# Eight attention sequences on one core: the weighted sums of two steps in one block, with tasks, buffers and small operations moved around it

**Trace summary.** One profiled execution on the slowest core, in us unless ns is written; L12 is line 12 of the kernel. 1 busy time (PEld: TensorE's weight loads), 2 busy tenths in 40 slices (PEclk: granted clock), 3 DMA queues, 4 the chain that ended last, 5 costly groups with the idle time before them and its releaser, 6 DMA issues.

```text
span 801.3 us, 12395 instructions
## 1 busy us (share of the span) xinstructions
PE 784.0 (98%) x4260; PEld 538.7 (67%) x4260; DVE 519.2 (65%) x929; ACT 442.9 (55%) x853; POOL 385.7 (48%) x298
## 2 busy tenths in 40 slices
PE   7999999999999999999999999999999999999997
PEld 4655555655655655655655654579888898988987
DVE  6798878778778778778778775673433425343242
ACT  3267677577677677677677686742413224242331
POOL 3574664764764764764764741463341422334111
PEclk9899999999999999999999999999999999999999
DMA  5702423323323223223223234001010101101010
GB/s 188 195 5 90 102 68 115 78 68 116 76 68 119 73 68 118 74 68 94 71 68 97 69 89 166 19 16 40 2 34 0 33 0 33 33 0 33 0 33 27
DMA packets 44976, 52.99 MB, mean 66 GB/s; under 512 B 14328, under 2 KB 26424, under 8 KB 44928
## 3 DMA queue, kind: packets, MB, share of 16 engines
q1 hardware_dynamic: 43648, 51.75, 21.8%
q10 hardware_dynamic: 1280, 0.62, 0.3%
HBM read 16.39 MB, written 4.47 MB: 26 GB/s over the span
## 4 chain that ended last, share of the span: by engine, by line
PE 90%; DVE 5%; DMA 2%; POOL 1%; ACT 1%; SPq 1%; issue 0%; POOLq 0%; DVEq 0%; ACTq 0%
PE ps L509 29%; PE ps L626 17%; PE ps L535 15%; PE ps L618 14%; PE ps L690 11%; DVE maxima L979 2%; PE ps L515 2%; DMA w_raw<-w2t 1%; DVE rope_s L1002 1%; DVE trig L1001 1%; DVE kv L1008 1%; DMA stack<-parts 0%; PE ps L554 0%; PE ps L575 0%; DMA x<-x_in 0%
## 5 line engine op out<-in xcount | busy, mean ns | idle before, releaser
L979 DVE TENSOR_REDUCE maxima<-ps 128x1 f32<-128x512 f32 x512 | 319.7, 681 | 73.1 <-PE ps L618 72.7
L767 ACT ACTIVATE probs<-ps 128x512 f32<-128x512 f32 x512 | 271.9, 607 | 110.6 <-PE ps L626 110.5
L626 PE MATMUL ps<-stack 97*128 97x512 f32 x512 | 215.0, 424 | 1.1 <-ACT probs L767 1.1
L618 PE MATMUL ps<-stack 96*128 96x512 f32 x512 | 207.8, 406 | 3.9 <-DVE maxima L979 2.2
L626 PEld LDWEIGHTS ps<-stack 97*128 97x128 f32 x512 | 96.2, 189 | 127.4 <-ACT probs L767 75.0
L535 PE MATMUL ps<-probs,v_ones 128*32 128x512 f32 x1024 | 136.4, 605 | 0.0
L825 ACT ACTIVATE silu_sb<-ps 128x512 f32<-128x512 f32 x64 | 38.3, 598 | 161.9 <-PE ps L509 161.9
L1116 POOL CAST stack<-rope_rows 48x4096 fp32r<-48x4096 f32 (+1 forms) x32 | 113.3, 3552 | 18.2 <-DMA rope_rows<-r_hi 18.0
L618 PEld LDWEIGHTS ps<-stack 96*128 96x128 f32 x512 | 97.8, 191 | 29.7 <-DVE maxima L979 11.3
L1038 DVE TENSOR_TENSOR hid<-ps,silu_sb 128x512 f32<-128x512 f32 x64 | 44.2, 690 | 97.2 <-PE ps L509 90.2
L509 PE MATMUL ps<-h_hi,w_hi 128*128 128x512 f32 x256 | 80.9, 397 | 0.0
(11 more groups left out here) (122 smaller groups left out, 982.6 us busy)
## 6 DMA issues: line engine op xcount, KB each, us to landing
stack<-parts SPq DMA_DIRECT2D x190, 128.0 KB, 2.7
x<-x_in SPq DMA_DIRECT2D x8, 512.0 KB, 4.0
attn<-pv_sb SPq DMA_DIRECT2D x32, 128.0 KB
inv<-inv_dram SPq DMA_DIRECT2D x16, 256.0 KB
out<-x SPq DMA_DIRECT2D x7, 512.0 KB, 3.1
gate_now<-gates_dram SPq DMA_DIRECT2D x16, 128.0 KB, 3.7
wmod_sb<-wmod SPq DMA_DIRECT2D x1, 1024.0 KB, 8.1
w_raw<-w2t SPq DMA_DIRECT2D x1, 1024.0 KB, 5.8
```

What stands on the lines that cost most here:

```text
L618: nc.tensor.matmul(ps[:, MAXB + max_turn[at], :], stack[mg][0:MROW, 0, j, qt * P:(qt + 1) * P], stack[mg][0:MROW, 1, j, :], start=True, st ...
L626: nc.tensor.matmul(ps[:, SCB + sc_turn[at], :], stack[g][0:MROW + 1, 1, j, kt * P:(kt + 1) * P], stack[g][0:MROW + 1, 0, j, :], start=True ...
L767: nc.scalar.activation(probs[:, s % 2, j, :], ps[:, SCB + sc_turn[J * s + j], :], ACT.Exp, scale=SCALE).then_inc(exp_done, 1)
L979: nc.vector.tensor_reduce(out=maxima[mg % 2][:, TT * j + qt:TT * j + qt + 1], in_=ps[:, MAXB + max_turn[at], :], axis=AX.X, op=ALU.max).th ...
```

**Old kernel.**

| what | value |
|---|---|
| time, median of 3 runs | 804.76 us (802.29 to 805.13) |
| time of the profiled execution | 803.13 us |
| its span | 801.3 us |
| PE busy | 784.0 us (98%), 4260 instructions |
| DVE busy | 519.2 us (65%) |
| ACT busy | 442.9 us (55%) |
| POOL busy | 385.7 us (48%) |
| chain that ended last | PE 90%, DVE 5%, DMA 2% |

**Task.**

```python
h = _layernorm(x) * (1 + ca) + sa
x = x + ga * attention(h)            # ga, gb: magnitude at least 0.25
h = _layernorm(x) * (1 + cb) + sb
x = x + gb * ffn(h)                  # W2 @ fwht(silu(W1 h) * (W3 h))

def attention(x):
    kv_latent = x @ w_kv_down
    k_c, v_c = kv_latent @ w_kv_up_k, kv_latent @ w_kv_up_v      # 16 heads
    q_c = x @ w_q_down @ w_q_up
    q, k = [q_c, rope(x @ w_q_rope)], [k_c, rope(x @ w_k_rope)]
    attn = softmax(q @ k.T / sqrt(2 * HEAD_DIM))
    return (attn @ v_c) @ w_out
```

**Patch.**

- The weighted sums of steps s-2 and s-1 are made together in the block of every even step s; the odd steps have none. In the last body this holds up to step 10, from 11 on each step has its own. The exponentials get a third buffer, `probs_c`.
- The tasks get places: at the head of a step, in the block ahead of the weighted sums, behind them, or at the step's end. In the steady bodies the long tasks (q, kvrope, out and some short ones) stand in odd steps, short ones (transposes of maxima, k1, hT0) in even steps behind the sums.
- DVE's reading of q, k (the low parts) and of two of the three pieces of kvrope comes at given tiles of a later step (`READ_AT`) or one tile later.
- The modulated h (hT0, hT1) of the sequence after the next is made in steps 12 and 15 of a body instead of steps 0 and 1 of the body after. So FIRST makes those of sequence 1 too, LAST none, and the statistics move.
- The guard of the gates goes from DVE to GpSimd, and `y_gated` gets a buffer of its own.

The diff, cut to its core ("..." marks what is left out):

```diff
...
+        probs_c = sb("probs_c", [P, J, S])
...
-        y_gated = h_raw[:, :, :].rearrange("p a (t d) -> p (a t) d", d=D)
+        y_gated = sb("y_gated", [P, TT, D])[:, :, :]
...
+        *stack, probs_ab, parts, v_ones = layer(
+            *((f"stack{g}", [P, 2, J, S], f32r) for g in range(NG)), ("probs_ab", [P, 2, J, S], f32),
...
+        probs_of = lambda n, s: (probs_ab[:, 0, :, :], probs_ab[:, 1, :, :], probs_c[:, :, :])[(STEPS * n + s) % 3]
...
-        TASKS = [
-            (0, "hT0", "ln"), (1, "hT1", "ln"), (2, "maxT1", "cur"), (3, "kvrope", "nxt"),
-            (4, "q0", "nxt"), (5, "k0", "nxt"), (6, "maxT2", "cur"), (7, "v0", "nxt"), (7, "fw0", "ffn"),
-            (8, "q1", "nxt"), (8, "fw1", "ffn"), (9, "k1", "nxt"), (9, "fw2", "ffn"), (10, "maxT3", "cur"),
-            (11, "out0", "prev"), (12, "out1", "prev"), (13, "v1", "nxt"), (13, "fw3", "ffn"),
-            (14, "maxT0", "nxt"),
+        AT_HEAD, AT_BLOCK, PAST_BLOCK, AT_END = range(4)
+        FIRST, SECOND = ("open", "nxt", "ln"), ("cur", "nxt", "ln")
+        MIDDLE, LAST = ("prev", "cur", "nxt", "ln"), ("prev", "cur", "ffn")
+        OPENING = [
+            (0, AT_BLOCK, "in0", "open"), (1, AT_BLOCK, "in1", "open"), (3, AT_BLOCK, "kvrope", "nxt"),
+            (4, AT_BLOCK, "q0", "nxt"), (5, AT_BLOCK, "k0", "nxt"), (7, AT_BLOCK, "v0", "nxt"), (8, AT_BLOCK, "q1", "nxt"),
+            (9, AT_BLOCK, "k1", "nxt"), (13, AT_BLOCK, "v1", "nxt"), (13, AT_END, "hT0", "ln"),
+            (14, AT_HEAD, "hT1", "ln"), (14, AT_BLOCK, "maxT0", "nxt"),
         ]
-        FIRST, SECOND = ("ln", "nxt"), ("cur", "ln", "nxt")
-        MIDDLE, LAST = ("prev", "cur", "ln", "nxt"), ("prev", "cur", "ln", "ffn")
+        STEADY = [
+            (1, AT_BLOCK, "q0", "nxt"), (2, PAST_BLOCK, "maxT1", "cur"), (3, AT_BLOCK, "kvrope", "nxt"),
+            (5, AT_BLOCK, "k0", "nxt"), (6, PAST_BLOCK, "maxT2", "cur"), (7, AT_BLOCK, "q1", "nxt"),
+            (8, PAST_BLOCK, "k1", "nxt"), (9, AT_BLOCK, "v0", "nxt"), (10, PAST_BLOCK, "maxT3", "cur"),
+            (11, AT_BLOCK, "out0", "prev"), (12, PAST_BLOCK, "hT0", "ln"), (13, AT_BLOCK, "out1", "prev"),
+            (14, PAST_BLOCK, "maxT0", "nxt"), (15, AT_HEAD, "v1", "nxt"), (15, AT_BLOCK, "hT1", "ln"),
+        ]
+        CLOSING = [
+            (2, AT_BLOCK, "maxT1", "cur"), (6, AT_BLOCK, "maxT2", "cur"), (7, AT_BLOCK, "fw0", "ffn"),
+            (8, AT_BLOCK, "fw1", "ffn"), (9, AT_BLOCK, "fw2", "ffn"), (10, AT_BLOCK, "maxT3", "cur"),
+            (11, AT_BLOCK, "out0", "prev"), (12, AT_BLOCK, "out1", "prev"), (13, AT_BLOCK, "fw3", "ffn"),
+        ]
+
+        def tasks_of(kinds):
+
+            return [t for t in {FIRST: OPENING, LAST: CLOSING}.get(kinds, STEADY) if t[3] in kinds]
...
-        NORMALISE_AT = [(7, 0), (7, 2), (8, 0), (8, 2), (11, 0)]
+        READ_AT = {(2, 0): "q0", (6, 2): "k0", (8, 0): "q1", (8, 3): "k1"}
+        AGGREGATE_AT = (8, 2)
+        SINGLE_FROM = 10
+        STATS_FIRST = {(7, 0): 0, (7, 2): 1, (8, 0): 2, (8, 2): 3}
+        AGGREGATE_FIRST = (8, 3)
...
-                                            probs[:, s % 2, j, :], start=pt == 0, stop=pt == TT - 1)
+                                            probs_of(b, s)[:, j, :], start=pt == 0, stop=pt == TT - 1)
...
                 elif name[0] == "q":
+                    wait(pe, h_hi_done, DT * (k.b + 2))
+                    wait(pe, h_lo_done, DT * (k.b + 2))
...
+                        if (j, tile) == (0, max_tile):
+                            for name in k.at(s, AT_HEAD):
+                                task(k, name)
                         if (j, tile) == (2, score_tile):
-                            for name in k.at(s):
+                            for name in k.at(s, AT_BLOCK):
                                 task(k, name)
-                            if s > 0 and k.cur:
+                            if s > 0 and s % 2 == 0 and k.cur and not (k.ffn and s > SINGLE_FROM):
+                                prob_v(k.b, s - 2)
+                                prob_v(k.b, s - 1)
+                            if k.ffn and s > SINGLE_FROM:
                                 prob_v(k.b, s - 1)
                             if s == 0 and k.prev:
+                                prob_v(k.b - 1, STEPS - 2)
                                 prob_v(k.b - 1, STEPS - 1)
+                        if (j, tile) == (2, score_tile):
+                            for name in k.at(s, PAST_BLOCK):
+                                task(k, name)
...
+                                pe.wait_ge(mod_sb, 4)
+                            nc.tensor.matmul(ps[:, bank, :], wkr_hi[:, 0, :], flat(wq_hi[:, :, :]), start=True, stop=True)
+                    for name in k.at(s, AT_END):
+                        task(k, name)
...
-                        if s in (1, 2) and j == 0 and k.kinds != FIRST:
-                            h_hi_part(k.b + 1, s - 1)
+                        if (s, j) == (0, 0) and k.prev:
+                            h_hi_part(k.b + 1, 1)
+                        if (s, j) == (13, 0) and k.ln and k.kinds != FIRST:
+                            h_hi_part(k.b + 2, 0)
...
-                        if j == J // 2:
-                            for name in k.at(s):
-                                read_task(k, name)
+                        for name in {0: k.at(s, AT_HEAD), J // 2: k.at(s, AT_BLOCK) + k.at(s, PAST_BLOCK)}.get(j, ()):
+                            read_task(k, name)
                         if k.cur:
                             exponentials(k, s, j)
+                    for name in k.at(s, AT_END):
+                        read_task(k, name)
+                if k.kinds == FIRST:
+                    for i in range(DT):
+                        h_hi_part(k.b + 2, i)
...
             def exponentials(k, s, j):
                 wait(act, sc_full, TILES * k.b + J * s + j + 1)
                 if j == 0:
-                    wait(act, pv_done, STEPS * k.b + s - 1)
-                nc.scalar.activation(probs[:, s % 2, j, :], ps[:, SCB + sc_turn[J * s + j], :], ACT.Exp, scale=SCALE).then_inc(exp_done, 1)
+                    wait(act, pv_done, STEPS * k.b + s - 2)
+                nc.scalar.activation(probs_of(k.b, s)[:, j, :], ps[:, SCB + sc_turn[J * s + j], :], ACT.Exp, scale=SCALE).then_inc(exp_done, 1)
...
-            def guarded_gates(step):
-
-                wait(dve, gate_step, step)
-                if step == 0:
-                    dve.wait_ge(gate_moved, 1)
-                    nc.vector.tensor_scalar(gate_row, gate_in, 0.0, 2.0, ALU.is_ge, ALU.mult).then_inc(gate_step, 1)
-                elif step == 1:
-                    nc.vector.tensor_scalar(gate_sign, gate_row, -1.0, None, ALU.add).then_inc(gate_step, 1)
-                elif step == 2:
-                    nc.vector.tensor_tensor(gate_row, gate_in, gate_sign, ALU.mult).then_inc(gate_step, 1)
-                else:
-                    nc.vector.scalar_tensor_tensor(out=gate_row, in0=gate_row, scalar=0.25, in1=gate_sign,
-                                                   op0=ALU.max, op1=ALU.mult).then_inc(gate_sb, 1)
...
-                    if k.kinds == SECOND and s < 4:
-                        guarded_gates(s)
...
+                        if (s, j) == (2, 2) and k.prev:
+                            invert_sums(k.b - 1, 1)
+                        if k.nxt and k.cur:
+                            if (s, j) in READ_AT:
+                                read_task(k, READ_AT[s, j])
+                            if s == 4 and j in (0, 2):
+                                read_kvrope(k, 1 if j == 0 else 2)
                         if j == J - 1:
-                            for name in k.at(s):
-                                read_task(k, name)
+                            for name in k.at(s, AT_BLOCK):
+                                if name[0] not in "qk" or k.kinds == FIRST or name == "kvrope":
+                                    read_task(k, name)
...
+                        if (s, j) == (10, 2) and k.cur:
                             invert_sums(k.b, 0)
...
+            def read_kvrope(k, piece):
+                bank = k.bank("kvrope")
+                turned = rope_c[0:PART, :]
+                if piece == 0:
+                    wait(dve, rlo_done, k.b + 1)
+                    wait(dve, misc_full, k.used("kvrope") + 1)
+                    if k.kinds == FIRST:
+                        dve.wait_ge(trig_in_sb, 16)
+                    nc.vector.tensor_tensor(turned, ps[LAT:LAT + PART, bank, :], trig[LAT:LAT + PART, :], ALU.mult).then_inc(rope_mul, 1)
+                elif piece == 1:
+                    nc.vector.tensor_tensor(rope_s[:, :], ps[LAT + PART:P, bank, :], trig[LAT + PART:P, :], ALU.mult).then_inc(rope_mul, 1)
+                    if k.kinds == FIRST:
+                        dve.wait_ge(rope_mul, 2)
+                        nc.vector.tensor_tensor(turned, turned, rope_s[:, :], ALU.add).then_inc(rope_added, 1)
+                else:
```

(125 more changed lines are left out.)

49 lines of the change are left out of this document (11 added, 38 removed).

**Predicted.** TensorE was taken to bound the steady bodies. At most 19 us from fewer switches, or 12, was taken as 16, less 2 to 3 us for stalls, the rest about nothing: 791 us, range 784 to 801.

**Effect.** The edit cost 0.51% of the run time.

The changed kernel takes 808.49 us (median of 11 runs, 806.1 to 810.42) against 804.46 us before (11 runs): a ratio of 1.0051, interval 1.0037 to 1.0066. It is half a per cent slower, where 791 us was forecast.

The account below looks back on a forecast made before the run.

Parts of the forecast that it names:

- the saved switches: Merging 8 pairs of blocks in each of seven sequences, 5 in the last: 61 switches fewer, at most 19 us saved.
- TensorE bounds the steady bodies: Steady bodies: TensorE busy 59.83 of 60 us, VectorE with 47.92 and ScalarE with 42.75 us of work.
- a block of weighted sums pays 0.31 us beyond its work: Each block takes 1.17 us against 0.86 of bare work; about 0.31 us goes to switching in and back.
- The 16 us that the prediction took: Saving assumed for all merged pairs, between 12 us (only the way back saved) and 19 us.
- Give back 2 to 3 us: Longer runs of tiles around short tasks stall, as VectorE needs 0.62 us per max tile: 2 to 3 us lost.
- The other side: Strongest way to a slower kernel: VectorE falls behind in bursts, 2.5 us per sequence, leaving 808 us; slower had chance 0.05.
- the longer start: The longer first body, which with VectorE's lag would leave 808 us; no size of its own given.
- The first body's gain and the last one's loss cancel: The first body gains transposes and modulation that the last one loses: about nothing in sum.
- the gates are small: The moved gates were taken as a small effect, with no size given.

**Why the prediction was wrong.**

The main cause of the measured 4 us loss: the change moves the service of tasks by ScalarE and VectorE into the runs of tiles, where these engines have no room, and the stalls of TensorE that follow cost more than the saved switches bring. With the readers made cheap (VectorE and ScalarE read half of each tile, TensorE's work unchanged) the change took the time from 801.24 to 783.14 us; with the readers as they are it took it from 804.46 to 808.49. By the price of the switches, 61 x 0.30, 18 us are saved, and so some 22 are lost; by the kernels with cheap readers 15 are saved and 19 lost, once 3.3 of their 18.1 us are left out, which are two stalls of the first sequence behind the gates' operations on VectorE.

- *TensorE bounds the steady bodies, and a block of weighted sums pays 0.31 us beyond its work.* Right. Two sums in one block took 2.04 us instead of 2.34, 0.30 us per pair; with cheap readers a steady body became 1.95 us shorter, 0.24 us per pair, with 0.8 us of stalls still in it. The 16 us that the prediction took for all 61 pairs is in this range. The Trainium skill, TensorEngine Tiling (Array Packing), "Key Properties", says that a change of the tiling mode drains TensorE; the sums use 32 columns of the array and the tiles beside them 128, and the 0.30 us agree with it. The type changes there too (fp32 for fp32r), and no run tells the two apart.
- *Give back 2 to 3 us for runs of tiles that VectorE can't follow.* This is the step that failed: that term measures 19 to 22 us. That runs around a short task would stall was right, but the size was not. In the profile a steady body lost 2.7 us at eight places (0.3 us at one place before) and another 0.5 us that no place shows, and there are seven such bodies. The term was put at a tenth because only the pace of the runs was weighed, by the 0.62 us of a max tile against three banks. What was overlooked is what else a block is: the pause in which the readers serve the task that stands ahead of it. In the steady bodies of the kernel before every task has sums of 1 us behind it, in which ScalarE reads the task and issues a transfer, or VectorE makes a low part. The change takes this away twice. The transposes of the maxima and the other short tasks stand behind the sums, so that ScalarE's 0.28 us of reading and 0.51 us of issue come ahead of ready exponentials; and the tasks of the odd steps have no sums behind them at all.
- *Both ways were measured.* With the changed arrangement but the sums of one step in each block the kernel took 824.65 us, 20.8 more than the 803.81 before. With the short tasks ahead of the sums again and VectorE's low parts in their tasks' own steps (single sums still) it took 805.46 us: so nearly all of the 20.8 us is the price of these two, with no doubled block. With the merging alone and the tasks at their old places it took 832.35 us: its longest stall, 1.5 us in a body, stood where kvrope's three VectorE operations of 0.69 us met a run of tiles instead of a pause.
- *The rearranging pays for itself with the doubled block, but not enough.* Short tasks ahead of the doubled block gave 802.54 us, 6 less than the change; ScalarE's reading of three of them moved behind the step's exponentials gave 804.33; short tasks ahead and the low parts in their own steps gave 806.57. Each of these arrangements moved stalls to other tasks; the best is 0.24% under the time before.
- *The other side: VectorE falls behind by 2.5 us per sequence, 808 us.* In its size that is nearly what happened (2.4 us saved, 2.9 lost per body), but a slower kernel got a chance of one in twenty, and the longer start that was to add to it did not show (41.3 us to the first score tile, 42.7 before). ScalarE had as large a part in it as VectorE: of the 5.9 us of visible waits in five bodies, 2.0 ended with VectorE and 3.9 with ScalarE.
- *The first body's gain and the last one's loss cancel, the gates are small.* The last body, with no tasks of a next sequence between its blocks, became 1.0 us longer, and the first showed no gain or loss that stands out of its spread (41.3 to 44.8 us in all profiles). The gates were not tried alone. With cheap readers and the gates still on VectorE two stalls behind them cost 3.3 us in the first sequence, so they are not small everywhere; with the earlier h, the third buffer, kvrope in pieces and the gates on GpSimd all in place, single sums and the tasks ahead the kernel took 805.46 against 804.55 us, so these parts together cost about 1 us.

ScalarE's stall comes from the order of its own instructions, as the trace shows: the exponentials of a ready tile start behind the task's reading. The Trainium skill, PSUM — Partial Sum Buffer, "Engine vs sequencer instructions", states that the queues of ScalarE, VectorE and GpSimd are strictly first in, first out, and the trace agrees: a score tile whose record ended at 231.36 us had its exponentials begun at 232.07, 0.7 us later, behind that reading.

How the loss divides between the short tasks and the late low parts can't be read exactly, since undoing one brings a wait of the other forward (with the short tasks ahead and the low parts still late, TensorE waited 1.26 us in step 6 for VectorE). An arrangement with the doubled block and no such waits was not found.

**What to carry to other kernels.**

A pause in a stream of tiles is not only a cost to the engine that pauses: ask which readers catch up in it and which side work they do there, and before you merge two pauses give that work a place. Judge it by the room of the readers in each run (here 0.47 us for a pair of tiles against 0.6 us of reading on each side), not by their share over a body, which was 80% and 71% and looked like room enough. To learn what a change is worth where nothing else binds, make the suspected readers cheap in both kernels and compare these, stage by stage: here 3.3 of 18.1 us came from something else that the change had moved.

**What the runs showed of the hardware.**

- Leaving and entering the weighted sums (128x32 weights in fp32 between 128x128-wide fp32r tiles) cost TensorE about as much for two steps' sums as for one: 0.31 us for one (1.17 less two halves of 0.43), 0.32 for two (2.04 less four halves of 0.43).
- A small transfer issued from ScalarE kept its queue for 0.51 us (16x128 maxima), nearly as long as the exponentials of a tile (0.6 us), and in program order with them.
- A tile that had to wait for a bank cost 0.34 us to the next start instead of 0.24, so a stall costs about 0.1 us more than the wait.
- Of VectorE's four operations on the gates (8x512 in SBUF) the first three started during operations of GpSimd in all three profiles that have them: they took 0.67 to 3.68 us, and each ended 0.27 to 0.55 us after the end of a GpSimd operation. The fourth took 0.67 us.
